# Attention and feed-forward block: zero matmuls in TensorE's waits of the last batch, its output on VectorE with a store for each token tile

### What does this kernel compute?

```python
x = x + layernorm(attention(layernorm(x)))                 # favor features, kv, division, projection
h = square(relu(layernorm(x) @ W_fc.T))
y = h @ W_proj.T
for _ in range(5):                                         # mem starts at 0
    mem = 0.9 * mem + y - (mem > 1)
    count += (mem > 1)
x = x + layernorm(count / 5)
```

### What does the change do?

Zero matmuls are put into TensorE's program at steps 19 and 20 (20 in all, into bank 6). The last batch's output is computed by VectorE, one token tile after the other, and each tile is stored by a DMA of its own, on a new semaphore. The other fifteen batches are untouched.

```diff
             def store_out(b):
+                if b == NB - 1:
+                    for t in range(NT):
+                        sp.wait_ge(s_last, t + 1)
+                        sp.dma_start(out_v[b][:, t, :], xo[b % 2][:, t, :]).then_inc(s_store[b % 2], 16)
+                    return
                 sp.wait_ge(s_xo, b + 1)
...
-            for p in range(2):
-                sp.wait_ge(s_store[p], 16 * (NB // 2))
+            sp.wait_ge(s_store[0], 16 * (NB // 2))
+            sp.wait_ge(s_store[1], 16 * (NB // 2 + NT - 1))
...
             def output(b):
                 p = b % 2
+                if b == NB - 1:
+                    return
...
-            def keep_busy(n):
+            def keep_busy(n, bank=5):
                 for _ in range(n):
-                    pe.matmul(psum[2][:, 512:1024], idle[:, 0:P], idle[:, :], start=True, stop=True)
+                    pe.matmul(psum[bank // 2][:, bank % 2 * 512:(bank % 2 + 1) * 512], idle[:, 0:P], idle[:, :], start=True, stop=True)
...
                 k_parts_transpose(t - 3, 1)
+                if t == NB + 4:
+                    keep_busy(2, 6)
                 x1_transposes(t - 5)
+                if t == NB + 3:
+                    keep_busy(2, 6)
                 out_transposes(t - 4)
                 k_subtraction(t - 3, 1)
                 q_parts_transposes(t - 3)
+                if t == NB + 4:
+                    keep_busy(2, 6)
                 ffn_in(t - 5)
                 att_transposes(t - 4)
                 kv_product(t - 3)
                 q_features_t(t - 3, 1)
+                if t == NB + 3:
+                    keep_busy(5, 6)
                 projection(t - 4)
...
+                if t == NB + 4:
+                    keep_busy(9, 6)
                 ffn_out(t - 5)
...
+            def last_output(b):
+                p = b % 2
+                dve.wait_ge(s_rstd[3], b + 1)
+                dve.wait_ge(s_nmean, b + 1)
+                wait(dve, s_cn, 2 * b)
+                wait(dve, s_xo, b)
+                dve.wait_ge(s_x1, 2 * (b + 1))
+                wait(dve, s_store[p], 16 * (b // 2))
+                for t in range(NT):
+                    dve.tensor_scalar(cn[:, t, :], cnt[p][0][:, t * D:(t + 1) * D], nmean[:, t:t + 1],
+                                      rstd[3][p][:, t:t + 1], ALU.add, ALU.mult).then_inc(s_cn, 1)
+                    dve.wait_ge(s_cn, 2 * b + t + 1)
+                    dve.tensor_tensor(xo[p][:, t, :], cn[:, t, :], x1[b % 3][:, t, :], ALU.add).then_inc(s_last, 1)
...
+            last_output(NB - 1)
```

More of the change, by code:

```diff
@@ L279, in sandwich_kernel @@
         s_xo = sem("s_xo")
+        s_last = sem("s_last")
         s_store = sems("s_store")
```

### What does the profiler show before the change?

The page is one execution under the profiler, slowest core; times in us unless marked ns, Lnnn a source line. Parts: engine busy times, 40 slices in busy tenths (PEclk is TensorE's granted clock), DMA queues, the critical chain, the costliest instruction groups (busy, mean ns, idle before and its releaser), DMA issues.

```text
span 259.1 us, 7596 instructions
## 1 busy us (share of the span) xinstructions
PE 231.6 (89%) x2551; PEld 166.5 (64%) x2551; DVE 197.6 (76%) x597; ACT 178.4 (69%) x361; POOL 141.0 (54%) x402
## 2 busy tenths in 40 slices
PE   8787879799999999999999999999999989897550
PEld 3453446577777777777777677777777757565440
DVE  3518476778889898989898989898989796937621
ACT  1442477787978787878787878787878767775410
POOL 5012323434448484848484857575766565672834
PEclk9999599999999999999999999999999999999975
DMA  5344121122222231313141403140422220000000
GB/s 177 125 123 141 41 88 59 56 90 62 85 61 85 61 105 53 115 48 103 53 126 31 134 28 120 34 133 22 134 54 84 73 71 23 3 20 23 20 20 20
DMA packets 24165, 18.81 MB, mean 73 GB/s; under 512 B 3136, under 2 KB 23744, under 8 KB 24128
## 3 DMA queue, kind: packets, MB, share of 16 engines
q1 hardware_dynamic: 23840, 17.35, 22.1%
q10 hardware_dynamic: 288, 0.98, 1.1%
HBM read 12.03 MB, written 6.29 MB: 71 GB/s over the span
## 4 chain that ended last, share of the span: by engine, by line
PE 80%; DVE 7%; ACT 5%; issue 3%; POOL 2%; DMA 1%; ACTq 0%; POOLq 0%; SPq 0%
PE wide L873 12%; PE wide L861 11%; PE wide L665 7%; PE wide L691 6%; PE wide L785 6%; PE wide L808 6%; PE wide L741 4%; PE wide L771 4%; PE wide L841 3%; PE wide L681 3%; PE wide L748 3%; PE wide L821 2%; PE wide L655 2%; DVE nmax_q L976 2%; PE wide L795 2%
## 5 line engine op out<-in xcount | busy, mean ns | idle before, releaser
L976 DVE TENSOR_REDUCE nmax_k<-wide 128x16 f32<-128x1024 f32 x32 | 39.2, 1224 | 14.1 <-PE wide L691 14.1
L390 POOL TENSOR_SCALAR var<-mv 128x2 f32<-128x2 f32 x64 | 15.8, 246 | 44.1 <-DVE mv L959 41.4
L976 DVE TENSOR_REDUCE nmax_q<-wide 128x16 f32<-128x1024 f32 x32 | 38.9, 1217 | 0.1
L392 POOL TENSOR_TENSOR rstd<-var,neg_half 128x2 f32<-128x2 f32 x48 | 34.3, 715 | 4.0
L873 PE MATMUL wide<-cst,hsq 128*128 128x128 f32 x256 | 34.2, 289 | 2.2 <-ACT hsq L595 2.2
L544 ACT ACTIVATE eq_t<-wide 128x1024 f32<-128x1024 f32 x32 | 32.6, 1019 | 3.3 <-PE wide L748 3.3
L552 ACT ACTIVATE ek<-wide 128x1024 f32<-128x1024 f32 x32 | 32.9, 1028 | 2.3 <-PE wide L771 2.1
L873 PEld LDWEIGHTS wide<-cst,hsq 128*128 128x128 f32 x256 | 31.0, 198 | 4.4 <-ACT hsq L595 2.8
L431 POOL CAST parts_k<-nmax_k 128x16 bf16<-128x16 f32 x32 | 6.3, 198 | 47.3 <-DVE nmax_k L976 47.3
L861 PE MATMUL wide<-x_t,wfc_t 128*128 128x256 f32 x128 | 31.1, 386 | 0.6 <-ACT x_t L583 0.6
L1054 DVE SCALAR_TENSOR_TENSOR cnt<-y_sb,cnt 128x256 f32<-128x256 f32 x64 | 27.9, 436 | 2.2
(11 more groups left out here) (108 smaller groups left out, 498.0 us busy)
## 6 DMA issues: line engine op xcount, KB each, us to landing
stack<-parts_dram SPq DMA_DIRECT2D x128, 64.0 KB, 2.3
xin<-in_x_dram SPq DMA_DIRECT2D x16, 128.0 KB, 2.4
parts_dram<-hi SPq DMA_DIRECT2D x16, 128.0 KB, 1.7
parts_dram<-lo SPq DMA_DIRECT2D x16, 128.0 KB, 1.8
out_dram<-xo SPq DMA_DIRECT2D x16, 128.0 KB, 1.9
cst<-in_rest_dram ACTq DMA_DIRECT2D x1, 704.0 KB, 4.1
cst<-in_front_dram SPq DMA_DIRECT2D x1, 321.0 KB, 3.1
ind<-in_indicator_dram ACTq DMA_DIRECT2D x1, 256.0 KB, 4.3
```

Of the source, the lines that this page charges most:

```text
L392: pool.tensor_tensor(rstd[k][p][:, :], var[k][:, :], exponent[:, :], ALU.pow).then_inc(s_rstd[k], 1)
L976: dve.tensor_reduce(nm[:, t, :], w.rearrange("p (h m) -> p h m", h=H), AX_X, ALU.max, negate=True).then_inc(s_done[t], 1)
```

### What were the times without the change?

| what | value |
| --- | --- |
| median of 3 runs | 260.49 us |
| profiled execution, own time | 260.9 us |
| profiled execution, span | 259.1 us |
| PE / DVE / ACT / POOL busy | 89% / 76% / 69% / 54% |
| granted TensorE clock, mean | 0.97 |

### Did it help?

Faster: a run takes 0.5% less time than it did.

| what | before | after |
| --- | --- | --- |
| median of 20 runs each | 260.81 us | 259.66 us |
| lowest and highest | 260.38 to 261.72 us | 257.15 to 260.48 us |
| profiled execution, own time | 260.9 us | 259.35 us |
| profiled execution, span | 259.1 us | 257.5 us |

The ratio after to before is 0.995, with a 95% interval of 0.9938 to 0.9962: about 1.3 us faster (0.005 of 260.8), or 1.15 us by the two medians. The forecast was 2 us off the 260.49 us of three runs, 0.3 us under the median of the 20. The runs after are spread over 3.3 us, those before over 1.3 us here, though a further set of 23 runs before spans 258.7 to 261.45 us.

What follows compares the result with a forecast made beforehand. The prediction took the kernel's end as one dependent chain with nothing to overlap, every wait counting in full. Savings of 1.4 + 0.45 + 0.1 = 1.95 us off 260.49 us gave 258.5 us, range 257.8 to 259.4 us.

Steps and rivals of the forecast that it cites:

- the term of 1.4 us: Last feed-forward output on TensorE: nine zero matmuls fill the wait ahead, so sixteen matmuls fall from 3.42 to about 2.05 us.
- The output: Last batch's output at the kernel's end: 0.45 us or a little more from VectorE, another 0.1 us from the split store.
- the first term: Moving cn and xo of the last output from GpSimd to VectorE, 1.25 us with waits: saves 0.45 us or a little more.
- The store: Last output's store in two: the second tile's store carries half the bytes, the first goes ahead; estimated 0.1 us saved.
- The way to be slower: Clock falls during the nine zero matmuls: 3.8 us, not 2.1; product grows to 4.1 us; about 262.3 us; slower, chance 0.03.

### Why was the prediction too large?

The kernel became faster, as forecast, but by 1.15 us (259.66 against 260.81 us, ratio 0.995, interval 0.9938 to 0.9962) and not by 2 us. The new output gives 0.77 us of that in the traces, so about 0.4 us is left for the zero matmuls, which were to bring 1.4 us.

**Main cause.** The change removes one low stretch of TensorE's clock, the one at the end, and the kernel before doesn't pay for that one in every execution. In its first trace the clock falls at 247.0 us, 0.4 us into the last product, which takes 3.42 us. In a second trace of the unchanged kernel, with the same instructions and the same wait of 2.20 us ahead of them, the product takes 2.05 us. That execution has its second low stretch at 49.8 to 53.2 us instead, which costs 1.62 us and lies where the change has no instruction. Of five traces of kernels without the change's zero matmuls three have a slow last product (3.29 to 3.42 us) and two have one of 2.05 us; in all three traces with them it takes 2.05 us. The traced executions can be put together from such parts. With nothing added but 11 zero matmuls in two waits near its start (at 22 to 26 us), and no low clock up to the end of the last product, the span of the kernel before is 255.86 us.

| traced execution | low stretch at the start | at 50 us | at the end | output | sum | span |
| --- | --- | --- | --- | --- | --- | --- |
| before, first | 1.70 | 0 | 1.37 | 0 | 258.9 | 259.1 |
| before, second | 1.98 | 1.62 | 0 | 0 | 259.5 | 259.5 |
| changed kernel | 2.22 | 0 | 0 | -0.77 | 257.3 | 257.5 |

The sum is 255.86 us and the columns to its left; it lacks 0.05 to 0.24 us. Each number at the start is the time between two marks, the start of a matmul at 24 us and that of another at 32 to 35 us, less the 8.21 us that it takes without a low clock; part of what the sums lack is that the first mark itself comes up to 0.18 us later than the 24.16 us of the trace that gives the 255.86 us. With the two waits filled these marks are 8.21 us apart in the changed kernel too, and from the second one to the last product it is 212.39 us without the change and 212.40 us with it. So the change itself costs nothing ahead of the end: the 2.22 us in its trace come from where the clock was low.

**The step that failed** is "If the clock holds, the product falls back to about 2.05 us: 1.4 us saved, all of it on the chain". The mechanism is right, and the duration too: 2.05 us measured, the nine zero matmuls in the wait with 0.26 us to spare. What failed is taking the price of one traced execution for that of all: the term of 1.4 us came to 0.7 us alone and to about 0.4 us next to the new output. With the zero matmuls alone the kernel took 260.11 us against 260.80 us: 0.7 us saved (ratio 0.9973, interval 0.9949 to 0.9996). With the new output alone it took 259.93 us, only 0.27 us more than with both. Where the start was filled as well, so that it held no low stretch, taking the change's zero matmuls away cost 1.40 us by the medians (257.34 to 258.74 us), but one of the six runs without them still took 257.40 us. Without either the zero matmuls or the new output, but with the start filled, three of six runs took 257.7 us and three 259.5 us.

**The output** was sized too low. Forecast were 0.45 us for moving it from GpSimd to VectorE and 0.1 us for the store in halves. From the start of cn to the end of xo the traces show 1.69 us before and 1.26 us after, so the first term was right with 0.43 us; the gap ahead of cn became 0.08 us shorter, which wasn't forecast. The store was mis-sized: from the end of xo to the end of the span it is 0.26 us less. Alone the output gave 0.87 us by the medians (259.93 against 260.80 us). By that alone the kernel would have come out faster than forecast.

**The way to be slower** that was named, a clock that falls in spite of the zero matmuls, isn't in the three traces with them: from the first of them to the end of the product the granted clock stays at 1.00. In its price nine zero matmuls at half the rate stand at 3.8 us, where twice the 2.1 us of the same text is 4.2 us; no run shows either.

**The range** was built from variations of the sum and not from the clock. The 20 runs after lie between 257.15 and 260.48 us. The low stretch at the start, which costs 1.70, 1.98 and 2.22 us in three traces depending on where in the program the clock falls, was not in it, though the low clock at 25 to 32 us stands in the slices of the page. The forecast also started from the median of three runs, 260.49 us, where that of 20 is 260.81 us; these 0.3 us are a part of the miss that has nothing to do with the mechanism.

The Trainium skill, page "TensorE: Matmul & The Clock Gate", section "What's actually happening", says that the gate's observation runs freely and isn't reset when a kernel starts, and that the same kernel can for that reason show different numbers of slow matmuls from run to run. The traces here agree that it differs by the execution: in two executions of the unchanged kernel the clock first fell between 25 and 26 us both times, but the second fall lay at 247.0 us in one and at 49.8 us in the other. By that rule the forecast would have been an average of executions that pay 1.4 us at the end and others that pay nothing there.

What stays open: how large the share of executions of each kind is, since only the traces show where the clock falls; what the fastest single runs are (257.15 us after the change, 258.7 us before), none of which was traced; and whether the changed kernel meets the low stretch at 50 us. A variant with its zero matmuls and the old output did, in its trace. Of the changed kernel's 20 runs the three at 260.3 to 260.5 us have a mean clock of 0.972 against 0.976 of its traced one, which would fit, but none of them was traced.

### What carries over to other kernels?

A stretch of low clock in one trace is a price that some executions pay. Before its removal is put into a sum, look at a second and third trace of the same kernel, and at the spread of the mean clock over the runs: 0.966 to 0.984 in 23 runs of the kernel before, most of which lie within 1 us of each other. Look at all waits that lead to a low clock, not only at the last one. At the end alone zero matmuls brought 0.7 us; with the two waits of the start filled already they brought 1.4 us by the medians and 1.1 us by the means; the start alone brought 2.2 us with 11 zero matmuls of 0.22 us each. These are sets of 4 to 12 runs that fall into groups, so the order is clearer than the sizes. A tail on GpSimd of a few small operations that nothing follows is worth moving to VectorE and storing in pieces: 0.77 us in each of the traces.

### What did the runs show of the hardware?

- After the same idle stretch of 2.20 us TensorE's clock fell to the 1.2 GHz level in one execution of the kernel before (0.4 us into the last product, which took 3.42 us) and stayed at the 2.4 GHz level in another (2.05 us).
- The clock also fell at 49.8 us. TensorE was busy for 0.98 us of the microsecond in which it fell, and its last wait, of 1.41 us, had ended at 48.0 us. In another execution of the same kernel, with the same wait of 1.41 us, it didn't fall there.
- Two executions whose low stretches lie at quite different places can take the same time within 0.2% (260.9 and 261.3 us). A small spread of the runs doesn't show that they have run alike.
- Zero matmuls in TensorE's last waits delayed nothing that can be seen: from the start of the last but one of these products to that of the last it is 7.76 us without them (238.84 to 246.60 us) and 7.77 us with them (239.44 to 247.21 us).
